# A graph network of four layers on one core: the finished 128 x 12,544 tile is stored by seven transfers instead of one

## The chip, the cores and the metric

The kernel runs on one core of one Trainium2 chip. The metric is the device time of one execution in microseconds. Three runs of the kernel before gave 7161.84, 7172.09 and 7164.16 us; the median is 7164.16 us.

## What is computed

The input is a graph with 12,500 nodes of 64 features and 412,500 directed edges, sorted by target, each with a weight. Four layers follow one another, and each adds its result to the node features and normalizes every row:

```python
x = layernorm(x + mean over edges of ([x_dst, x_src - x_dst] @ W0.T + b0))            # EDGE
x = layernorm(x + tanh(sum over edges of norm(w) * (x @ W1)[src] + b1))              # GCN
x = layernorm(x + (segment_sum((x * deg**-0.5)[src], dst) @ W2) * deg**-0.5 + b2)     # NORM
n = segment_sum(w * x[src], dst)
x = layernorm(x + leaky((x + n) @ Wgc.T + bgc) + leaky((x * n) @ Wbi.T + bbi))        # BI
```

Every layer needs, for each target node, a sum over its sources. EDGE and NORM need the same unweighted sum pattern, GCN and BI the same weighted one.

## The kernel before, in words

The kernel turns the sparse sums into dense matrix products. The nodes are cut into T = 98 tiles of 128. For each target tile a matrix A of 128 source slots by 98 x 128 = 12,544 columns holds how often (EDGE: counts, bf16, 25,088 bytes a row, 3136 KB a tile) or with what weight (GCN: f32, 50,176 bytes a row, 6272 KB a tile) each source node stands at each target node. A first stage of some 300 us builds the edge table and the edge codes.

EDGE and GCN are loops over the 98 tiles, run by `sweep`: six tiles written out, then a hardware loop whose body holds six tiles (BODY = 6), then the rest written out. The instructions of TensorE for a body are far more than the loop of any other engine holds. For each tile, in 16 units (`UNITS`):

- VectorE makes one-hot rows from the codes (`hot`; lines 875, 878, and in GCN three products of line 887), four batches a tile, two buffers.
- TensorE multiplies one-hot rows into PSUM (`form`, line 1168), and in between multiplies the tile before by the node features (`main`, line 1146 in EDGE and 1150 in GCN), 98 products a tile.
- ScalarE copies each formed unit from PSUM into A (`evict`, line 584). A has two buffers in `big`; before it writes the first unit of tile t it waits until the products of tile t-1 and the store of tile t-2 have ended (`L[n].stored`, two semaphores, one for each buffer).
- SyncE (the queue SP) loads the codes two tiles ahead (line 423) once the one-hot rows of the tile are made, then waits for the last of the 16 evictions and stores A to DRAM (line 438): `counts_d` in EDGE, `weights_d` in GCN. In GCN every second tile has one more small store behind it (`planes_d`, line 444), for which VectorE waits two tiles later.

NORM and BI form nothing. They load the stored tiles again in halves (line 456; 12,544 bytes a row in NORM with six slots, 25,088 bytes a row in BI with four slots), and TensorE multiplies them (lines 1146 and 1150). They begin after the last stores have landed.

The transfers of SP, the transfers of ScalarE's queue and the loading of the engines' own instructions use the same 16 DMA engines. The profile lists them as separate queues: q1 is SP's, q10 ScalarE's, q8 the instructions.

Of the kernel before, what the change touches and what calls it, by code (L numbers as in the profile page):

```python
# [19 lines left out]
EDGE, GCN, NORM, BI = range(4)  # L20
# [54 lines left out]
def dense(nc, flag, x, src, dst, edge_weight, w0, b0, w1, b1, w2, b2, w_gc, b_gc, w_bi, b_bi, out):  # L75
    V, D = x.shape
    E = src.shape[0]
    T = -(-V // P)
# [12 lines left out]
    NP = NB // PB  # L91
    CW = 5 * SLOTS * 2
    S3 = 3 * D
    AW = T * P
    assert T == 2 * NB and NB == NP * PB and T % BODY == 2 and 0 < REST < SLOTS and 0 < MORE < P
    assert T <= P and (T * P - 1) >> 8 < NB and D == SLOTS

# [6 lines left out]
    with ExitStack() as ctx:  # L104
# [248 lines left out]
        L = []  # L353
# [39 lines left out]
        @block.sync  # L393
        def _(sp):
            sp.sem_inc(L[GCN].moved, 16)
            with nc.allow_non_contiguous_dma(reason="weights are transposed, biases repeated, last ones of rows"):
                sp.wait_ge(c_xpad, 1)
                sp.dma_start(X[:, 0:T - 1, :],
                             x[0:(T - 1) * P, :].rearrange("(t p) f -> p t f", p=P)).then_inc(c_x, 16)
                sp.dma_start(X[0:WT, T - 1, :], x[(T - 1) * P:V, :]).then_inc(c_x, 16)  # L400
                sp.wait_ge(c_lastpad, 1)
                ends = dst[0:MAIN * SLOTS].rearrange("(p k s) -> p k s", p=P, s=SLOTS)
                sp.dma_start(last[:, 0:KL], ends[:, :, SLOTS - 1]).then_inc(p_last, 16)
                ends = dst[MAIN * SLOTS:FULL * SLOTS].rearrange("(p s) -> p s", s=SLOTS)
                sp.dma_start(last[0:MORE, KL:KL + 1], ends[:, SLOTS - 1:SLOTS]).then_inc(p_last, 16)
                fill_table(sp, 1, dst)
                fill_table(sp, 0, src)

                for b in range(NP):
                    sp.wait_ge(g_dup, 2 * (b + 1))  # L410
                    sp.wait_ge(g_w3, b + 1)
                    sp.dma_start(codes_d[2 * PB * b:2 * PB * (b + 1), :, :].rearrange("t p c -> p t c"),
                                 cbuf[:, :, :, :, :].rearrange("p t k s e -> p t (k s e)")).then_inc(g_stored, 16)

                for n in (EDGE, GCN):
                    used = 2 if n == EDGE else 5
                    A = A_c if n == EDGE else A_w
                    store = counts_d if n == EDGE else weights_d
                    if n == EDGE:
                        sp.wait_ge(g_stored, 16 * NP)  # L420

                    def load_codes(k_tile, s):
                        sp.dma_start(codes[s][:, 0:used, :, :].rearrange("p k s e -> p (k s e)"),
                                     codes_d[bass.ds(k_tile, 1), :, 0:used * 2 * SLOTS].rearrange("a p c -> (a p) c")
                                     ).then_inc(L[n].codes[s], 16)

                    if n == GCN:
                        sp.wait_ge(L[EDGE].hot, T * BATCHES)
                    load_codes(0, 0)
                    load_codes(1, 1)  # L430

                    def step_of(st):
                        if st.within(0, T - 2):
                            sp.wait_ge(L[n].hot, st.lin(BATCHES, BATCHES))
                            load_codes(st.lin(1, 2), st.j % 2)
                        if st.within(0, T):
                            sp.wait_ge(L[n].evicted, st.lin(UNITS, UNITS))
                            sp.dma_start(tile_of(store, st),
                                         A[st.j % 2].rearrange("p t d -> p (t d)")).then_inc(L[n].stored[st.j % 2], 16)
                        if n == GCN:  # L440
                            q = st.pair(4, PAIRS)
                            if q is not None:
                                sp.wait_ge(L[n].plane3, q + 1 + n * PAIRS)
                                sp.dma_start(planes_d[:, bass.ds(q * 2, 2), :],
                                             plane_st[:, :, :, :].rearrange("p t k c -> p t (k c)")
                                             ).then_inc(L[n].moved, 16)
                    sweep(sp, TURNS, T + 7, step_of)

                for n in (NORM, BI):
                    count = 6 if n == NORM else 4  # L450
                    slots = slots_c if n == NORM else slots_w
                    store = counts_d if n == NORM else weights_d

                    def load_half(st, h):
                        s = (2 * st.j + h) % count
                        sp.dma_start(slots[s].rearrange("p t d -> p (t d)"),
                                     tile_of(store, st)[:, h * HALF * P:(h + 1) * HALF * P]
                                     ).then_inc(L[n].loaded[s], 16)

                    def step_of(st):  # L460
                        for h in (0, 1):
                            if st.within(3 if n == NORM else 2, T):
                                sp.wait_ge(L[n].half, st.lin(2, h - count + 1))
                            elif st.at(0) and h == 0:
                                if n == BI:
                                    sp.wait_ge(L[NORM].half, 2 * T)
                                else:
                                    sp.wait_ge(L[GCN].main, T)
                                    sp.wait_ge(L[GCN].stored[0], 16 * (T // 2))
                                    sp.wait_ge(L[GCN].stored[1], 16 * (T // 2))  # L470
                                    sp.wait_ge(L[GCN].moved, 16 * PAIRS + 16)
                                    sp.dma_start(planes[:, :, :], planes_d[:, :, :]).then_inc(planes_in, 16)
                            if st.within(0, T):
                                load_half(st, h)
                    sweep(sp, TURNS, T, step_of)
# [49 lines left out]
        def _(act):  # L525
# [45 lines left out]
            for n in (EDGE, GCN):  # L571
                A = A_c if n == EDGE else A_w

                def evict(st, u):
                    act.wait_ge(L[n].formed, st.lin(UNITS, u + 1))
                    if u == 0:
                        if st.within(2, T):
                            act.wait_ge(L[n].main, st.lin(1, -1))
                            act.wait_ge(L[n].stored[st.j % 2], st.turns(2, 16, 0))
                        elif n == GCN:  # L580
                            act.wait_ge(L[EDGE].main, T)
                            act.wait_ge(L[EDGE].stored[0], 16 * (T // 2))
                            act.wait_ge(L[EDGE].stored[1], 16 * (T // 2))
                    nc.scalar.activation(  # L584
                        A[st.j % 2][:, :, u * UNIT:(u + 1) * UNIT].rearrange("p t (c e) -> p t c e", e=2),
                        F[u % 2][:, :, :].rearrange("p e (c w) -> p w c e", w=P)[:, 0:T, :, :],
# [1102 lines left out]
```

## Time and profile before

| | |
|---|---|
| median of three runs | 7164.16 us |
| the profiled execution's own time | 7169.05 us |
| its span, first to last instruction | 7167.3 us |
| TensorE matmul busy | 5900.8 us, 82% |
| VectorE busy | 3516.9 us, 49% |
| ScalarE busy | 2728.5 us, 38% |
| mean granted TensorE clock | 0.922 of full speed |
| moved by the DMA engines | 1987.45 MB in 219,260 packets |
| EDGE, GCN, NORM, BI by the stretches below | 1631, 2865, 828 and 1533 us |

How to read it: busy time is the share of the span in which an engine has an instruction in work. "PEclk" is the TensorE clock that was granted, 1.00 is 2.4 GHz and 0.50 is 1.2 GHz. An entry `<- issue` in a view of waits is time in which an engine stood still and no semaphore, buffer or transfer of the program explains it. A packet in the DMA part is one contiguous row that one DMA engine moves: a store of a tile has 128 of them, eight on each of the 16 engines.

### The profile page before, as it was taken

To read this page: it belongs to the slowest core of one execution; us is meant where nothing else is said; L and a number is where in the kernel's file an instruction comes from. 1 tells how busy PE (TensorE), PEld (TensorE's weight loads), DVE (VectorE), ACT (ScalarE), POOL (GpSimd) and SP (SyncE) were. 2 spreads that over 40 slices of the span, in tenths; PEclk is the share of its full clock that TensorE was granted. 3 is DMA by queue.
4 is the path that set the end of the run, shared out by engine and by line. 5 is a ranking of instruction groups with operands and counts; after the bars stand their busy time and mean duration, and the time that the engine had idled before them with its cause. 6 is when DMAs were issued, how large, how long until landed. Compare 5 with 4: busy or idle time off the path is not lost.

```text
span 7167.3 us, 244005 instructions
## 1 busy us (share of the span) xinstructions
PE 5900.8 (82%) x109827; PEld 5318.3 (74%) x109827; DVE 3516.9 (49%) x6114; ACT 2728.5 (38%) x3811; POOL 120.5 (2%) x121
## 2 busy tenths in 40 slices
PE   4388888888888888888888888879999888888887
PEld 3376676667677777777777777769999878877787
DVE  5865565555667776766677776651111111111111
ACT  1477777777644444444444444440000000000000
POOL 3300000000000000000000000000000000000000
PEclk6699999999999999999999999989999999999999
DMA  6554444444455555555555555559999999999998
GB/s 138 200 210 188 203 203 186 196 192 203 190 238 225 237 230 229 238 227 225 225 225 230 238 230 234 225 226 420 398 397 396 373 428 418 419 420 425 420 419 367
DMA packets 219260, 1987.45 MB, mean 277 GB/s; under 512 B 91220, under 2 KB 138228, under 8 KB 142932
## 3 DMA queue, kind: packets, MB, share of 16 engines
q1 hardware_dynamic: 168432, 1946.27, 65.5%
q0 software_dynamic: 6272, 19.27, 0.9%
q8 instruction: 912, 14.94, 0.8%
q10 hardware_dynamic: 43619, 6.77, 0.6%
q14 instruction: 25, 0.20, 0.0%
HBM read 1004.06 MB, written 978.09 MB: 277 GB/s over the span
## 4 chain that ended last, share of the span: by engine, by line
PE 70%; DMA 12%; issue 11%; ACT 4%; DVE 2%; ACTq 1%; SPq 0%; DVEq 0%
PE main L1150 25%; PE main L1146 23%; PE form L1168 18%; DMA big<-weights 11%; ACT big L584 3%; PE turned_ps L1123 1%; PE mixed_ps L1142 1%; PE form L1090 1%; PE mixed_ps L1131 1%; ACT hot L549 0%; DVE hot L878 0%; PE form L1083 0%; DMA planes_d<-plane_st 0%; ACT L565 0%; DMA big<-counts 0%
## 5 line engine op out<-in xcount | busy, mean ns | idle before, releaser
L584 ACT ACTIVATE big<-form 128x784 bf16<-128x784 f32 (+1 forms) x3136 | 2434.9, 822 | 1869.5 <-PE form L1168 1857.7
L1168 PE MATMUL form<-hot 64*128 64x98 bf16 x50176 | 1571.2, 210 | 587.6 <-issue 401.6
L1168 PEld LDWEIGHTS form<-hot 64*128 64x128 bf16 x50176 | 1248.1, 97 | 923.7 <-issue 635.3
L875 DVE TENSOR_TENSOR hot<-iota_bf,code_tile 128x1568 bf16<-128x1568 bf16 x784 | 764.1, 975 | 1508.2 <-PE form L1168 1503.6
L1146 PE MATMUL main<-big 128*128 128x192 bf16 x16072 | 1475.3, 249 | 25.4 <-DMA big<-counts 21.7
L1150 PE MATMUL main<-big,XS 128*64 128x128 f32 x19208 | 1319.2, 289 | 183.8 <-issue 183.8
L1150 PE MATMUL main<-big,X 128*64 128x128 f32 x19208 | 1181.6, 283 | 249.9 <-DMA big<-weights 148.3
L1146 PEld LDWEIGHTS main<-big 128*128 128x128 bf16 x16072 | 1310.2, 99 | 88.2 <-issue 27.6
L1150 PEld LDWEIGHTS main<-big,X 128*64 128x64 f32 x19208 | 1116.6, 143 | 295.1 <-issue 143.7
L1150 PEld LDWEIGHTS main<-big,XS 128*64 128x64 f32 x19208 | 1126.5, 144 | 262.2 <-issue 204.1
L887 DVE TENSOR_TENSOR hot<-hot,code_tile 128x1568 bf16<-128x1568 bf16 x1176 | 1100.1, 968 | 0.0
L878 DVE TENSOR_TENSOR hot<-iota_bf,code_tile 128x2048 bf16<-128x2048 bf16 x784 | 954.9, 1218 | 0.0
L848 DVE COPY msum<-main 128x128 f32<-128x128 f32 x196 | 56.5, 288 | 984.8 <-PE main L1150 984.8
L565 ACT ACTIVATE rstd<-spread 128x2 f32<-128x2 f32 x196 | 39.5, 201 | 1203.9 <-DVE spread L832 1203.3
L629 ACT ACTIVATE cat_t<-turned_ps 128x256 f32<-128x256 f32 x49 | 18.8, 383 | 1049.4 <-PE turned_ps L1123 1049.4
L843 DVE TENSOR_REDUCE sm<-main 128x64 f32<-128x192 f32 x196 | 69.5, 355 | 635.3 <-PE main L1146 635.3
L1146 PE MATMUL main<-big,hot 128*128 128x192 bf16 x3136 | 264.0, 246 | 0.0
L1146 PEld LDWEIGHTS main<-big,hot 128*128 128x128 bf16 x3136 | 259.2, 98 | 0.0
L1056 DVE TENSOR_TENSOR cat<-X,mixed_ps 128x128 f32<-128x128 f32 x49 | 14.1, 288 | 315.1 <-PE mixed_ps L1142 315.1
L518 POOL DMA_INDIRECT big<-edge_table,index x98 | 116.8, 1192 | 137.5 <-DMA edge_table<-pad 69.5
L1101 PE MATMUL form<-ident,big 128*128 128x128 f32 x49 | 12.3, 428 | 119.0 <-DVE hot L733 119.0
L1101 PEld LDWEIGHTS form<-ident,big 128*128 128x128 f32 x49 | 9.5, 223 | 121.4 <-DVE hot L733 107.2
(143 smaller groups left out, 1751.8 us busy)
## 6 DMA issues: line engine op xcount, KB each, us to landing
weights<-big SPq DMA_DIRECT2D x98, 6272.0 KB, 18.4
big<-weights SPq DMA_DIRECT2D x196, 3136.0 KB, 23.3
counts<-big SPq DMA_DIRECT2D x98, 3136.0 KB, 10.8
big<-counts SPq DMA_DIRECT2D x132, 1568.0 KB, 8.6
hot<-counts SPq DMA_DIRECT2D x64, 1568.0 KB, 8.4
codes<-hot SPq DMA_DIRECT2D x7, 2240.0 KB, 9.4
code_tile<-codes SPq DMA_DIRECT2D x98, 160.0 KB, 2.2
code_tile<-codes SPq DMA_DIRECT2D x98, 64.0 KB, 2.4
```

What stands on the lines that cost most here:

```text
L518: pool.indirect_dma_start(G[s][:, k, :, :].rearrange("p a b -> p (a b)"), None, table[:, :, :].rearrange("r a b -> r (a b)"), bass.Indirec ...
L584: nc.scalar.activation(A[st.j % 2][:, :, u * UNIT:(u + 1) * UNIT].rearrange("p t (c e) -> p t c e", e=2), F[u % 2][:, :, :].rearrange("p e ...
L875: nc.vector.tensor_tensor(cells(one_hi[par]), lanes(T), against(1, T), ALU.is_equal).then_inc(L[n].hi_hot, 1)
L878: low = nc.vector.tensor_tensor(cells(one_lo[par]), lanes(P), against(0, P), ALU.is_equal)
L887: weigh = nc.vector.tensor_tensor(cells(one_w[par][k]), cells(one_hi[par]), against(2 + k, T), ALU.mult)
L1090: mixed = nc.tensor.matmul(wide(1)[:, t * 2 * D:(t + 1) * 2 * D], xt_b[:, t * P:(t + 1) * P], w0_cat[:, :], start=True, stop=True)
L1123: turned = nc.tensor.matmul(E0[0:rows, t * P:(t + 1) * P], tile[:, t, :], ident[:, :], start=True, stop=True)
L1131: mixed = nc.tensor.matmul(E1[:, at + t * D:at + (t + 1) * D], xt[:, t * P:(t + 1) * P], weight, start=True, stop=True)
L1142: summed = nc.tensor.matmul(E1[:, t * D:(t + 1) * D], msum[:, t, :], fold[:, :], start=True, stop=True)
L1146: return nc.tensor.matmul(M[par][:, 0:S3], tile, planes[:, hi, :], start=(hi == 0), stop=(hi == T - 1))
L1150: return nc.tensor.matmul(M[par][side:side + D, 0:P], source[:, hi, :], tile, start=(hi < 2), stop=(hi >= T - 2))
L1168: formed = nc.tensor.matmul(F[u % 2][:, e, c * P:c * P + T], one_lo[par][rows, col, :], marks[rows, col, :], start=(k == 0), stop=(n == ED ...
```

## The change

The tile's 12,544 columns are cut into seven parts of 1792 columns (3584 bytes a row in EDGE, 7168 in GCN). SP waits for the last eviction once, as before, and then issues seven transfers one behind the other, each over all 128 rows of one part; source, destination and the bytes moved are the same. Each transfer adds 16 to the same semaphore, so that a whole store now adds 112, and the three places that wait for stores count in steps of 112.

```diff
+    STORES = 7
+    STORED = 16 * STORES
+    PART = AW // STORES
@@ SP, EDGE and GCN
                             sp.wait_ge(L[n].evicted, st.lin(UNITS, UNITS))
-                            sp.dma_start(tile_of(store, st),
-                                         A[st.j % 2].rearrange("p t d -> p (t d)")).then_inc(L[n].stored[st.j % 2], 16)
+                            for c in range(STORES):
+                                part = slice(c * PART, (c + 1) * PART)
+                                sp.dma_start(tile_of(store, st)[:, part],
+                                             A[st.j % 2].rearrange("p t d -> p (t d)")[:, part]
+                                             ).then_inc(L[n].stored[st.j % 2], 16)
@@ SP, before the loads of NORM
-                                    sp.wait_ge(L[GCN].stored[0], 16 * (T // 2))
-                                    sp.wait_ge(L[GCN].stored[1], 16 * (T // 2))
+                                    sp.wait_ge(L[GCN].stored[0], STORED * (T // 2))
+                                    sp.wait_ge(L[GCN].stored[1], STORED * (T // 2))
@@ ScalarE, evict, first unit of a tile
-                            act.wait_ge(L[n].stored[st.j % 2], st.turns(2, 16, 0))
+                            act.wait_ge(L[n].stored[st.j % 2], st.turns(2, STORED, 0))
                         elif n == GCN:
                             act.wait_ge(L[EDGE].main, T)
-                            act.wait_ge(L[EDGE].stored[0], 16 * (T // 2))
-                            act.wait_ge(L[EDGE].stored[1], 16 * (T // 2))
+                            act.wait_ge(L[EDGE].stored[0], STORED * (T // 2))
+                            act.wait_ge(L[EDGE].stored[1], STORED * (T // 2))
```

On SP, in the body of EDGE's loop, a tile before the change is one load of codes and one store (`ISA` and `REGISTER_ALU` compute addresses; line 423 loads the codes, 438 stores):

```order
L434 REGISTER_ALU
L423 ISA
L423 DMA code_tile<-codes 128x256
L437 REGISTER_ALU
L438 DMA counts<-big 128x12544
```

and after it (lines 426 and 443 are the same two statements):

```order
L437 REGISTER_ALU
L426 ISA
L426 DMA code_tile<-codes 128x256
L440 REGISTER_ALU
L443 DMA counts<-big 128x1792 x7
```

The one store became seven with a seventh of the width; the load of codes stands where it stood. In the body of GCN's loop, where the small store of planes stands behind the tile's, SP has before the change:

```order
L423 ISA [waits hot_1]
L423 DMA code_tile<-codes 128x640
L437 REGISTER_ALU
L438 DMA weights<-big 128x12544 [waits evicted_1]
L443 REGISTER_ALU
L444 ISA [waits plane3]
L444 DMA planes_d<-plane_st 128x384
```

and after it:

```order
L426 ISA [waits hot_1]
L426 DMA code_tile<-codes 128x640
L440 REGISTER_ALU
L443 DMA weights<-big 128x1792 [waits evicted_1]
L443 DMA weights<-big 128x1792 x6
L449 REGISTER_ALU
L450 ISA [waits plane3]
L450 DMA planes_d<-plane_st 128x384
```

Only the first of the seven waits; the store of planes now stands behind seven transfers. TensorE, VectorE and ScalarE have the same instructions in the same order.

## Rows read from the trace of the kernel before

**Rows 1.** The four layers as stretches: busy us (instructions) by engine, PEclk, DMA share, GB/s

```profile
310.00:1941.00 1631.00, 1367.38 (x22412) 1135.03 (x22412) 945.81 (x1513) 1218.07 (x1700) 0.00 (x0) 0.94 0.48 199
1941.00:4806.00 2865.00, 2357.30 (x57408) 2098.86 (x57408) 2008.85 (x2905) 1389.90 (x1854) 0.00 (x0) 0.92 0.55 230
4806.00:5634.00 828.00, 799.17 (x9617) 797.62 (x9618) 154.97 (x657) 29.05 (x104) 0.00 (x0) 0.98 0.96 387
5634.00:7167.00 1533.00, 1270.97 (x19806) 1198.52 (x19803) 193.16 (x796) 29.25 (x100) 0.00 (x0) 0.93 0.98 415
```

**Rows 2.** The page's chain that ended last, by engine

```profile
PE 70%; DMA 12%; issue 11%; ACT 4%; DVE 2%; ACTq 1%; SPq 0%; DVEq 0%
```

**Rows 3.** TensorE's waits in EDGE (first) and GCN: total us, times, longest

```profile
PE form L1168 <- issue: 139.4, 28, 7.0
...
PE form L1168 <- issue: 262.2, 91, 6.7
PE main L1150 <- issue: 183.8, 97, 2.9
```

**Rows 4.** TensorE in order of time in a GCN tile: start us, us, instructions

```profile
3011.47 0.56 PE L1168 MATMUL form<-hot 64*128 64x98 bf16 x18
3015.01 1.41 PE L1168 MATMUL form<-hot 64*128 64x98 bf16 x30 [2.97 <-issue]
3016.35 2.66 PE L1150 MATMUL main<-big,XS 128*64 128x128 f32 x28
3018.94 1.21 PE L1168 MATMUL form<-hot 64*128 64x98 bf16 x48
3020.08 1.31 PE L1150 MATMUL main<-big,XS 128*64 128x128 f32 x20
3022.41 0.33 PE L1150 MATMUL main<-big,XS 128*64 128x128 f32 x2 [1.02 <-issue]
```

**Rows 5.** The page's instruction queue: packets, MB, share of 16 engines

```profile
q8 instruction: 912, 14.94, 0.8%
```

**Rows 6.** GCN, DMA queues from 3015.01 to 3020.00, then 3020.00 to 3020.10

```profile
q1 hardware_dynamic: 46, 1.66, 78.2%
...
q8 instruction: 1, 0.02, 58.2%
```

**Rows 7.** BI: TensorE's block from 5845.53 on; DMA queues from 5849.85 to 5849.95

```profile
5845.53:5852.99 7.46, 7.46 (x132) 7.17 (x130) 1.97 (x7) 0.00 (x0) 0.00 (x0) 1.00 1.00 426
...
q8 instruction: 1, 0.02, 66.8%
```

**Rows 8.** NORM: TensorE's block from 4857.44; DMA queues 4857.44 to 4859.10, 4859.10 to 4859.30

```profile
4857.44:4867.95 10.51, 10.51 (x130) 10.51 (x129) 3.06 (x13) 0.51 (x2) 0.00 (x0) 1.00 1.01 424
...
q1 hardware_dynamic: 68, 0.70, 100.1%
...
q8 instruction: 1, 0.02, 33.4%
```

**Rows 9.** TensorE at a turn of EDGE's loop, in order of time

```profile
1086.08 0.35 PE L1168 MATMUL form<-hot 64*128 64x98 bf16 x7 [3.60 <-issue]
1092.84 0.59 PE L1168 MATMUL form<-hot 64*128 64x98 bf16 x9 [6.41 <-issue]
```

**Rows 10.** Four us in GCN before the stall of rows 4, and four behind it

```profile
3008.00:3012.00 4.00, 4.00 (x108) 3.50 (x105) 4.00 (x8) 1.54 (x2) 0.00 (x0) 1.00 1.24 527
3015.00:3019.00 4.00, 3.99 (x62) 3.67 (x63) 2.54 (x5) 3.02 (x4) 0.00 (x0) 0.59 0.94 401
```

**Rows 11.** The page's DMA issues: count, KB each, median us to landing

```profile
weights<-big SPq DMA_DIRECT2D x98, 6272.0 KB, 18.4
...
counts<-big SPq DMA_DIRECT2D x98, 3136.0 KB, 10.8
big<-counts SPq DMA_DIRECT2D x132, 1568.0 KB, 8.6
```

## The prediction

> **What bounds the kernel now.** I first read the four layers as stretches [rows 1]: EDGE and GCN take 4496 of 7167 us, and these alone store tiles. TensorE is busy for 1367 of 1631 us and 2357 of 2865 us there, VectorE for 946 and 2009; the DMA engines work half of the time. So the stores look cheap: 6272 KB land in 18.4 us [rows 11], and a GCN tile takes 2865/98 = 29.2 us. Nobody waits for a store. The chain of waits says what the rest is: TensorE 70%, and 11% "issue", a stop that no semaphore explains [rows 2]. TensorE's waits put it at 139.4 us in EDGE and 262.2 + 183.8 = 446 us in GCN [rows 3].
>
> The order of time shows what such a stop is. TensorE stops at 3012.03, resumes at 3015.01, stops again at 3021.39 and resumes at 3022.41 [rows 4]. Between the two stops stand 30 + 28 + 48 + 20 = 126 matmuls with as many weight loads, some 256 instructions. The instruction queue moved 14.94 MB in 912 packets, 16.4 KB each [rows 5], that is, one packet for such a block. And the packet of the next block is seen: none from 3015.01 to 3020.00, one at 3020.00 to 3020.10 [rows 6], and 2.4 us later TensorE goes on. So the load of a block starts only after TensorE has entered the block before it, and here it started 5.0 us late. I counted on from these stops in steps of 256 instructions and found the same delay at other borders. In BI, where 25 KB rows are loaded without a pause, it is 5849.85 - 5845.53 = 4.3 us [rows 7]. In NORM, where 12.5 KB rows are loaded without a pause (q1 at 100.1%), it is 4859.10 - 4857.44 = 1.7 us [rows 8]. GCN's store has 50 KB rows. The DMA engine is as full in the last two as in a store; what differs is the length of a row. All stops of over 1 us that I looked up in both layers lie within a store or at a turn of the loop. The store is therefore not waited for, but it holds up TensorE's instructions.
>
> The Trainium skill ("Runtime: NRT & Kernel Launch", Instruction fetch mechanics) says the same of the blocks: 16 KiB, 256 instructions, the next fetched while one executes, a branch breaking the sequence; "mostly hidden", which this trace does not bear out.
>
> **The change part by part.** The bytes are the same. A row becomes 7168 bytes in GCN and 3584 in EDGE, 98 x 6 more transfers of 128 rows in each layer.
>
> Delay of a block. With the 2.4 us from the packet's start to the next matmul, the time from one border to the next possible one is 5.0 + 2.4 = 7.4 us at 50 KB, 4.3 + 2.4 = 6.7 us at 25 KB and 1.7 + 2.4 = 4.1 us at 12.5 KB. The new rows are shorter than all three. By the nearest row it is 4.1 us, and it can't fall below 2.4 us plus a fraction; I take 3.7 us. From above the bound is 6.7 us, if the 1.7 us of NORM had another reason.
>
> GCN, ordinary blocks. A tile has 57,408 x 2/256/98 = 4.6 blocks [rows 1], and 2357 us over 98 x 4.6 blocks is 5.2 us each, so at 3.7 us nothing stops. The 15 turns of the loop stay: the first block behind a turn must be loaded in any case (3.1 us in GCN, estimated like EDGE's 3.6 us [rows 9]), and the second is needed before the first is used up. In EDGE that second one took 1092.84 - 1086.08 = 6.8 us, stop 6.4 us. In GCN some 50 matmuls stand ahead of it, which at the low clock (62 in 4 us [rows 10]) last some 2 to 3 us, I take 2.1; at 3.7 us it leaves 1.6 us. What stays in GCN is 15 x (3.1 + 1.6) = 70 us, and what goes is 446 - 70 = 376 us.
>
> GCN, the clock. Before the stop of rows 4 the granted clock was 1.00 (2.4 GHz) and 108 matmuls fell in 4 us; behind it it was 0.59, mostly the 1.2 GHz level, and 62 fell [rows 10]. A mean of 0.92 [rows 1] means (1 - 0.92) x 2 x 2865 = 458 us at the low level. About 150 us belong to the 15 turns, by the clock of the turn that I looked at; the rest belongs to single stops of over 2.4 us, and goes with them. Up to half of 308 us is then given back; I take 110 us, because some of that time TensorE was standing.
>
> EDGE. Its blocks take over 7 us and hide even 6.7 us; only the turns stop, 139.4 us in 28 waits. The second stop falls from 6.4 to 3.7 - 0.35 = 3.3 us: 15 x 3.1 = 46 us. With a shorter low clock behind it (at 0.94, some 190 us in all) I add 14: 60 us.
>
> What hides the new costs. SP issues a store in 0.34 us; with the address instruction each, seven take some 3 to 4 us of a queue that otherwise waits for evictions, and its next wait ends some 9 us later, since the codes are loaded once three quarters of the next tile's one-hot rows are made. The first part leaves as early as the whole store did. Landing: two sizes give (18.4 - 10.8) us for 3136 KB, so 3.2 us are fixed and 7.6 us are per 3136 KB [rows 11]. NORM moves 387 GB/s in transfers of 1568 KB that land after 8.6 us each and lie over one another, so transfers on one queue don't pay the fixed part in turn. I count the landing at +0.5 us. ScalarE needs the buffer one whole tile later: in EDGE (1631 - 15 x 9.6)/98 = 15.2 us against 10.8, in GCN 24 us (the new tile) against 18.4. That cover of 4 us is what the change may use up; beyond it each microsecond costs 98 us a layer. The wait for the first eviction has nothing new behind it but the store of planes, for which VectorE waits two tiles later. The ends of EDGE and GCN keep their chains: after the last store of GCN the small store still waits behind 6272 KB.
>
> Next bound. GCN then needs 24.2 us a tile, VectorE 2009/98 = 20.5 us and ScalarE 14. VectorE is not late at the mean, but with two buffers it is the next one. NORM and BI load the same rows as before: nothing.
>
> Sum: 376 + 110 + 60 = 546 us. From the profiled execution's 7169 us that leaves 6623; the median of the runs is 5 us lower: 6618 us. I say 6620.
>
> **Where the skill speaks against the change.** The rows: NORM's 1568 KB transfers reach 387 GB/s [rows 1], and their pieces are three and a half times EDGE's 448 KB. The Trainium skill ("DMA: Bandwidth & Descriptors", Rules for kernel authors) advises 1 MiB or more a transfer and to join small ones; by its fit for another kind of queue, 2.0 us + bytes/436e3, an estimate for seven of EDGE's parts in turn is 21 us, where the layer's period is 15.2 us. Rival C is that case, priced from rows. The trace shows no such small hardware-queue store; by overlap the sum above stands. The same page (Queues, rings and completion order) has the engine change rings only between packets of some 9 to 17 descriptors. By that, a block would wait for the rest of a store's eight rows, and a part would set it free at each of seven ends; the trace has it enter after 5.0 us in the midst of a store of 15 us, so it is not so strict.
>
> **Rivals.**
> A. The delay hardly depends on the row. For it: from 50 to 25 KB it falls only from 5.0 to 4.3 us, and a straight line from there has 3.6 us at no length. Against it: 1.7 us in NORM. Then a border to border time is 3.7 + 2.4 = 6.1 us, and a GCN block of 5 us still stops for 1.1 us. Of the 376 us some 200 go; the stops are too short to lower the clock mostly, 70 us; EDGE 15. About 6880 us.
> B. The change doesn't reach the instructions at all: the seven transfers lie in the ring together, and the block waits for a share of bytes, whatever the cut. For it: the same bytes are queued at the same time. Against it: the same NORM rows, where several loads are queued. 7160 us.
> C. Slower: the seven parts pay the fixed 3.2 us in turn. EDGE lands after 7 x (7.6/7 + 3.2) = 30 us, GCN after 7 x (15.2/7 + 3.2) = 37.6 us; ScalarE's first eviction then waits for the store, and a tile takes these times: 98 x (30 - 16.6) + 98 x (37.6 - 29.2) = 2140 us more, 9300 us. It decides against the gain as soon as the landing passes the new period by 5 us. Against it: NORM's overlapping loads. For it: no row of a cut store.
>
> **How the numbers follow.** Forecast 0.76, A 0.13, B 0.06, C 0.05. The forecast's own range is 6540 (all 154 us of clock, 2.9 us a block) to 6740 (no clock given back and VectorE late here and there). To hold 8 in 10 with A in view the range is 6530 to 6890. No change here means within 0.2%, or 14 us, about what this kernel's measurement can tell. Faster: forecast, A and a sixth of B, 0.90; same 0.05; slower 0.05.
>
> **What would show it.** TensorE's "issue" waits in GCN fall from 446 to 60 to 90 us, and all that are left stand at the 15 turns; the clock of that stretch rises to 0.97 or so, and its length falls to some 2380 us. EDGE falls to 1570 us, its second stop at a turn to some 3.3 us. NORM and BI stay within a few us. In a store the next block's packet starts within 2 us of TensorE's entry. ScalarE has no wait for the tile it stored. The packets rise by 98 x 2 x 128 x 6 = 150,528. If the delay is still over 3 us, A is right; if ScalarE waits for landings, C; if the "issue" waits stand as they were, B, and my step from row length to delay is wrong.

## The result

| | before | after |
|---|---|---|
| median of four runs, us | 7163.0 (7160.48 to 7172.09) | 7075.98 (7075.39 to 7082.17) |
| span of the profiled execution, us | 7167.3 | 7080.4 |
| mean granted clock | 0.922 | 0.928 |

The ratio is 0.9878, with a 95% interval of 0.9861 to 0.9895. The kernel became 87 us faster, not 546, and its time lies outside the range of 6530 to 6890 us. The sign is the forecast one; the size is a sixth of it.

For the stretches I now take the borders that the kernel itself sets, SP's first load of codes or tiles of each layer. First EDGE and GCN before (the columns are those of [rows 1]):

```profile
294.40:1923.90 1629.50, 1364.69 (x22434) 1130.20 (x22435) 949.50 (x1502) 1227.68 (x1710) 0.00 (x0) 0.94 0.48 197
1923.90:4822.80 2898.90, 2373.40 (x57537) 2112.74 (x57534) 2023.31 (x2957) 1395.93 (x1867) 0.00 (x0) 0.92 0.55 228
```

and the four layers after:

```profile
295.00:1886.40 1591.40, 1371.00 (x22505) 1138.30 (x22506) 950.04 (x1504) 1226.83 (x1711) 0.00 (x0) 0.95 0.53 204
1886.40:4737.00 2850.60, 2359.24 (x57466) 2094.70 (x57463) 2022.84 (x2955) 1394.89 (x1866) 0.00 (x0) 0.93 0.58 231
4737.00:5548.20 811.20, 793.81 (x9604) 793.40 (x9604) 147.52 (x625) 24.61 (x96) 0.00 (x0) 0.99 0.97 394
5548.20:7080.00 1531.80, 1276.76 (x19797) 1205.14 (x19796) 193.13 (x796) 29.29 (x100) 0.00 (x0) 0.93 0.98 415
```

EDGE lost 38 us and GCN 48 us; NORM and BI stayed (812.2 and 1532.2 before by the same borders). TensorE's waits in EDGE and then in GCN, to be held against [rows 3]:

```profile
PE form L1174 <- issue: 103.2, 28, 4.2
...
PE form L1174 <- issue: 268.2, 111, 5.3
PE main L1156 <- issue: 138.0, 96, 3.0
```

In GCN 446 us of stops became 406, in 207 stops instead of 188. In EDGE 139.4 became 103.2. The page's chain [rows 2] tells the same, "issue" 10% where it was 11%:

```profile
PE 71%; DMA 12%; issue 10%; ACT 4%; DVE 2%; ACTq 1%; SPq 0%; DVEq 0%
```

A place that answers to [rows 4] is this, TensorE in a GCN tile at about the same time:

```profile
3007.12 0.44 PE L1156 MATMUL main<-big,XS 128*64 128x128 f32 x4
3008.93 1.53 PE L1156 MATMUL main<-big,XS 128*64 128x128 f32 x24 [1.37 <-issue]
3010.40 1.21 PE L1174 MATMUL form<-hot 64*128 64x98 bf16 x48
3011.54 1.75 PE L1156 MATMUL main<-big,XS 128*64 128x128 f32 x28
3013.22 0.69 PE L1174 MATMUL form<-hot 64*128 64x98 bf16 x24
3014.24 0.22 PE L1174 MATMUL form<-hot 64*128 64x98 bf16 x2 [0.32 <-ACT big L590]
3016.43 1.08 PE L1174 MATMUL form<-hot 64*128 64x98 bf16 x22 [1.97 <-issue]
```

24 + 48 + 28 + 24 + 2 = 126 matmuls stand between two stops again. The DMA queues from 3008.93 to 3014.00, and from 3014.00 to 3014.10:

```profile
q1 hardware_dynamic: 328, 2.12, 102.8%
...
q1 hardware_dynamic: 4, 0.03, 68.6%
q8 instruction: 1, 0.02, 57.6%
```

The block's packet started at 3014.02, 5.1 us after TensorE entered the block before it. With 50 KB rows it had been 5.0 us [rows 6]; the rows are 7 times shorter and the delay is the same. It is not this place alone: over all blocks of GCN that TensorE entered from a stop while a store was moving, the median is 5.05 us before (32 blocks) and 5.06 us after (94). That overturns the forecast.

### The profile page after: what moved, and what is told of

Read it like the earlier page. It is cut to its first block, busy times and chain, and to the rows that moved or that the text cites. A ratio compares the mean times of both kernels' runs of the same rounds, so it can differ in the third digit from the quotient of the medians.

```text
span 7080.4 us, 246441 instructions
## 1 busy us (share of the span) xinstructions
PE 5898.8 (83%) x109827; PEld 5315.0 (75%) x109827; DVE 3517.0 (50%) x6114; ACT 2726.7 (39%) x3811; POOL 120.5 (2%) x121
## 2 busy tenths in 40 slices
DMA packets 388605, 1987.54 MB, mean 281 GB/s; under 512 B 110035, under 2 KB 157043, under 8 KB 337363
## 3 DMA queue, kind: packets, MB, share of 16 engines
q0 software_dynamic: 6272, 19.27, 0.9%
## 4 chain that ended last, share of the span: by engine, by line
PE 71%; DMA 12%; issue 10%; ACT 4%; DVE 2%; ACTq 1%; SPq 0%; DVEq 0%
PE main L1156 25%; PE main L1152 24%; PE form L1174 18%; DMA big<-weights 11%; ACT big L590 3%; PE turned_ps L1129 1%; PE mixed_ps L1148 1%; PE form L1096 1%; PE mixed_ps L1137 1%; ACT L571 1%; ACT hot L555 1%; DVE hot L884 0%; PE form L1089 0%; DMA big<-counts 0%; DVE big L723 0%
## 5 line engine op out<-in xcount | busy, mean ns | idle before, releaser
L524 POOL DMA_INDIRECT big<-edge_table,index x98 | 116.8, 1191 | 138.5 <-DMA edge_table<-pad 65.7
```

The source lines that it names most:

```text
L524: pool.indirect_dma_start(G[s][:, k, :, :].rearrange("p a b -> p (a b)"), None, table[:, :, :].rearrange("r a b -> r (a b)"), bass.Indirec ...
```

## The experiments

**How the delay is counted.** Counting in steps of 256 instructions from TensorE's stops gives the borders of its blocks. The delay is the time from entering a block to the start of the next packet on q8. The table holds medians over the borders at which a store's rows were being moved, by my counting, with the number of borders. Which borders are taken in moves the upper medians (4.4 to 5.2 us) by up to 0.5 us and those of EDGE by up to 0.9 us, so the order of the first four rows is not shown; the step in GCN from 4.55 down to 2.6 and 2.3 is far larger.

| store | rows, bytes | one row takes, ns | 16 rows, us | delay, us (n) |
|---|---|---|---|---|
| before, GCN | 50,176 | 1859 | 29.7 | 5.19 (102) |
| before, EDGE | 25,088 | 931 | 14.9 | 4.75 (65) |
| e2, EDGE / GCN | 12,544 | 472 | 7.6 | 4.40 (68) / 4.58 (154) |
| after, GCN | 7168 | 275 | 4.4 | 4.55 (176) |
| after, EDGE | 3584 | 141 | 2.3 | 2.53 (82) |
| e3, GCN | 3584 | 141 | 2.3 | 2.28 (300) |
| e3, EDGE | 1792 | 75 | 1.2 | 1.60 (102) |
| e6, GCN | 1792 | 75 | 1.2 | 1.22 (338) |
| e5, GCN, 64 rows a transfer | 7168 | 315 | 5.0 (8 rows: 2.5) | 2.63 (379) |

With no tile transfer in flight the delay is 0.5 to 1.3 us. (Behind a stop in EDGE it is longer even so, 3.3 us at the median before and 4.6 us in e4; why is open.)

**What the counting hides.** A counted border is the start of a matmul, and matmuls wait in line: at the turn at 5825.79 in BI, before the change, TensorE's branch had been taken while 18 matmuls of the turn it left still started, until 5826.9. So where TensorE crosses a border without a stop, the block was entered earlier than counted, and the delay comes out too short. Behind a stop nothing is in line, and the entry is seen. The medians of such seen entries in GCN are 5.05 us before (32), 5.21 in e2 (79), 5.06 after (94), 2.91 in e5 (49), 2.74 in e3 (14), 2.03 in e6 (10), and 1.1 to 1.3 us with no tile transfer in flight. The borders crossed without a stop have 4.00 us in e2 and 3.85 us after, 1.2 us less than the seen ones; in e3, e5 and e6 they have 0.4 to 0.8 us less, and only before the change no less (5.22). The turns are a second measure without counting, from TensorE's going on behind the first stop to the packet that ends the second:

| at the turns, us (medians of 10 to 14) | before | e2 | after | e5 | e3 | e6 | e4, hardly any store |
|---|---|---|---|---|---|---|---|
| GCN | 5.42 | 4.54 | 3.98 | 2.82 | 2.28 | 1.48 | 0.68 |
| EDGE | 5.06 | 3.71 | 2.37 | | 1.55 | | 0.61 |

All three measures agree on the large step between after and e3, and on the order below it. They differ on whether seven parts shortened the delay in GCN at all (5.19 to 4.55, 5.05 to 5.06, 5.42 to 3.98).

A transfer of 128 rows has 8 rows on each DMA engine, so 16 rows are two transfers. The theory W of the texts that follow is that a block's packet waits for what the engine has already taken on, some two transfers' share, up to a limit of 4.4 to 5.2 us. e2's text still counts it in rows (16) or bytes (110 KB); e5 was made to tell rows from transfers. The forecast's theory was that the length of the row sets it. All kernels are edits of the kernel after, in which the number of transfers is a pair, (EDGE, GCN).

### e1: which layer the 87 us came from

```diff
-    STORES = 7
+    STORES = (1, 7)
```

> GCN's stores in seven parts (7168-byte rows), EDGE's whole. In the trace of the changed kernel EDGE became about 45 us shorter and GCN about 41 us. If the layers are independent, this has GCN's gain alone: about 7120 us. If the gain of GCN came from EDGE (clock, or an earlier start), it stays at 7160.

Measured: 7125.21 us, ratio 0.9938 (0.9921 to 0.9954). EDGE is 1630.4 us long as before, GCN 2858.2, as after within 8 us. The two layers' gains are separate and add up: 38 and 41 to 48 us.

### e2: rows as in NORM

```diff
-    STORES = 7
+    STORES = (2, 4)
```

Both layers now store rows of 12,544 bytes, the rows for which I had read 1.7 us in NORM.

> EDGE's stores in two parts, GCN's in four: 12,544-byte rows in both, as NORM loads them. Theory R (my prediction): the length of a row sets how late TensorE's next block of instructions starts; 12.5 KB rows delayed it by 1.7 us in NORM, so it is 1.7 us here, the stops in GCN vanish, about 6650 us. Theory W: a block waits behind what the DMA engine has already taken on, some 16 rows or some 110 KB, whichever is less (3584-byte rows 2.5 us, 7168-byte rows 4.8, 25 KB rows 4.7, 50 KB rows 5.2), and NORM's delay is short only because its loads are issued one at a time with little behind them. Then 12.5 KB rows delay by 4 to 5 us here and the time is 7110 to 7165 us.

Measured: 7144.36 us (six runs, 7130.93 to 7152.29; the profiled one is the fastest of them), ratio 0.9968 (0.9955 to 0.998). EDGE and GCN:

```profile
294.30:1895.60 1601.30, 1361.26 (x22437) 1129.79 (x22438) 949.74 (x1504) 1227.03 (x1710) 0.00 (x0) 0.95 0.49 201
1895.60:4785.20 2889.60, 2368.76 (x57534) 2106.33 (x57531) 2023.00 (x2957) 1394.85 (x1867) 0.00 (x0) 0.93 0.56 229
```

GCN lost 9 us and EDGE 28. By the forecast's own step, 1.7 us for a 12,544-byte row, the whole would have taken 6650 us. The delay is 4.4 to 4.6 us as counted, and 5.2 us where the entry is seen. A store with rows of this length holds a block up about as long as one with 50 KB rows, so the length of the row does not set the delay here.

### e3: fourteen transfers

```diff
-    STORES = 7
+    STORES = (14, 14)
```

> Fourteen parts in both layers: 3584-byte rows in GCN, 1792-byte rows in EDGE. Theory W: 16 rows are now 57 KB in GCN, the delay falls from 4.8 to about 2.6 us as it did in EDGE with rows of that length, TensorE's blocks of 5 us hide it, GCN's issue waits fall from 404 to under 150 us, about 6720 us. EDGE falls by another 15 us. A theory in which only the bytes queued count has 7076 us as with seven parts.

Measured: 6615.62 us, ratio 0.9229 (0.9214 to 0.9245), clock 0.945. EDGE and GCN:

```profile
294.60:1869.10 1574.50, 1367.57 (x22526) 1136.28 (x22527) 950.09 (x1505) 1226.90 (x1711) 0.00 (x0) 0.96 0.58 206
1869.10:4271.30 2402.20, 2229.39 (x57444) 1993.11 (x57443) 2019.78 (x2955) 1391.29 (x1866) 0.00 (x0) 0.97 0.72 274
```

TensorE's waits in EDGE (first) and in GCN:

```profile
PE form L1175 <- issue: 89.9, 28, 3.5
...
PE form L1175 <- issue: 79.0, 38, 3.4
```

GCN's stops fell from 406 us after the change to 79; no stop on `main` is left. Of the 448 us that GCN lost against after, 327 are stops and 130 are TensorE's own busy time at the higher clock; the time came out 104 us under the text's 6720. A block in the midst of a store: TensorE entered it at 2807.86, and the DMA queues from there to 2809.84, then to 2809.94, are:

```profile
q1 hardware_dynamic: 237, 0.77, 101.5%
...
q8 instruction: 1, 0.02, 58.2%
```

2.0 us, with the DMA engines as full as in the rows of after. This is the effect that the change was forecast to have, at half of its row length: a block of some 5 us hides 2.3 + 2.4 us, and it does not hide 4.55 + 2.4.

### e4: hardly any store

```diff
+                                if not (st.fixed() and st.i == 0):
+                                    part = slice(0, P)
```

From the second turn of a loop on, only the first 128 columns of a tile are stored, in one transfer; NORM and BI load tiles of the first turn again and again, as many bytes as ever.

> Leaves out most of the store: from the seventh tile on only 128 of 12,544 columns are stored, in one transfer, and NORM and BI load the first six stored tiles again and again. What the stores cost TensorE's instruction loads in all: both theories have only the stops at the 15 turns of each loop left, EDGE about 60 us and GCN about 480 us shorter, 6600 us.

Measured: 6595.84 us, ratio 0.9204 (0.9188 to 0.9219).

```profile
295.30:1854.50 1559.20, 1360.83 (x22431) 1127.88 (x22432) 949.49 (x1502) 1226.33 (x1709) 0.00 (x0) 0.95 0.06 21
1854.50:4248.60 2394.10, 2230.85 (x57540) 1999.55 (x57537) 2020.46 (x2957) 1390.69 (x1868) 0.00 (x0) 0.97 0.09 31
```

All that stores can cost by holding up TensorE is 7167 - 6596 = 571 us; 87 of them went with seven transfers, 551 with fourteen. The bytes alone were not the price, since e3 stores every byte and is 20 us behind.

### e5: seven widths, each in two transfers of 64 rows

```diff
+    STORES = (14, 7)
...
+                                for rows in (slice(0, P),) if n == EDGE else (slice(0, P // 2), slice(P // 2, P)):
+                                    sp.dma_start(tile_of(store, st)[rows, part],
```

In GCN the row has 7168 bytes as after, and the number of transfers is 14 as in e3. What is counted tells rows from transfers.

> EDGE in fourteen parts; GCN in seven parts of width, each part as two transfers of 64 rows: 7168-byte rows, but four rows a DMA engine in a transfer in place of eight. If what a block of instructions waits behind is counted in rows (16), the delay in GCN stays at the 4.6 us of the seven whole parts, the GCN stretch at about 2850 us, in all 7065 us. If it is counted in transfers (two, which were 16 rows in the fourteen-part kernel), it is eight rows, the delay falls to some 2.6 us, the stretch to some 2400 us, in all 6620 us. If bytes alone count, the delay stays at 4.6 us too.

Measured: 6765.91 us, ratio 0.9438 (0.9422 to 0.9453). GCN:

```profile
1871.50:4424.20 2552.70, 2262.96 (x57441) 2012.55 (x57440) 2025.38 (x2954) 1394.96 (x1866) 0.00 (x0) 0.96 0.90 258
```

298 us less than after with rows of the same length. The delay fell from 4.55 to 2.63 us, the time of 8 rows (2.5), so the unit is two transfers and not 16 rows. The time is nearer to the 6620 us of that reading than to the 7065 us of the two others, but it missed it by 146 us. GCN is 150 us longer than in e3: 60 us are stops on "issue" (138.5 against 79.0), 31 are waits for ScalarE (90.7 against 59.7), 26 waits for VectorE (28.6 against 10.0 on one-hot rows, 15.6 against 8.5 on the sum), 34 TensorE's busy time. A row of 7168 bytes took 315 ns at the median instead of 275, and one in ten took 561 ns or more; why half of the partitions at a time make some rows twice as slow is open. The Trainium skill ("DMA: Bandwidth & Descriptors", Rules for kernel authors) says "Don't bother" of two transfers to disjoint halves of the partitions, since both spread over the same DMA engines. For bandwidth this run agrees, and the halves even cost some: the DMA engines were busy for 0.90 of the time, against 0.72 in e3 with the same bytes. For another queue that has to get in between it does not.

### e6: 28 transfers in GCN

```diff
+    STORES = (14, 28)
```

> EDGE in fourteen parts, GCN in 28 (1792-byte rows), against fourteen in both. With 16 rows taken on the delay falls from 2.3 to about 1.5 us, as in EDGE with rows of this length. The ordinary blocks hide 2.3 us already, so only the second stop at the 15 turns gains, 0.8 us each, 12 us, unless SP, which then issues 28 transfers a tile and blocks while the queue is full, is late with the codes. 6600 to 6620 us; over 6650 us if SP has become the bound.

Measured: 6592.5 us (6587.95 to 6594.43), ratio 0.9198 (0.9183 to 0.9214), the best of the kernels that store and load everything, and 8 us below the text's range. GCN:

```profile
1870.60:4242.30 2371.70, 2215.74 (x57445) 1986.30 (x57444) 2019.19 (x2955) 1389.10 (x1866) 0.00 (x0) 0.97 0.78 278
```

TensorE's stops in GCN:

```profile
PE form L1175 <- issue: 52.0, 19, 3.2
```

A GCN tile takes 24.2 us. All stops of over 0.8 us with an instruction packet ahead of them stand within 15 us behind one of the 15 turns of the loop, here and in e3; the forecast had 70 us for them, and 79 (e3) and 52 us are left. Below a delay of 2.3 us little is to be had: GCN is another 30 us shorter, the median 23 us.

### e7: the loads of BI cut in seven

From e3; each of BI's loads of 3136 KB becomes seven transfers with rows of 3584 bytes.

```diff
+                        pieces = 1 if n == NORM else 7
+                        wide = HALF * P // pieces
+                        for c in range(pieces):
+                            sp.dma_start(slots[s].rearrange("p t d -> p (t d)")[:, c * wide:(c + 1) * wide],
```

> Fourteen parts in both layers, and BI's loads in seven parts each (3584-byte rows in place of 25,088). The delay in BI falls from 4.2 to about 2.4 us and its issue stops at turns from 100 us to some 60 us. But BI is bound by its loads (DMA share 0.98), and a 3584-byte row takes 141 ns where 1/7 of a 25,088-byte row is 133 ns, 6% more. The loss outweighs the gain: BI from 1532 to 1580-1620 us, in all 6660 to 6700 us. If the stops bounded BI rather than the loads, it gets 40 us shorter.

Measured: 6695.53 us, ratio 0.9344 (0.9329 to 0.936), 80 us slower than e3, all of it in BI. BI of e3, then of this kernel:

```profile
5083.40:6616.00 1532.60, 1265.66 (x19796) 1194.05 (x19796) 192.94 (x796) 29.26 (x100) 0.00 (x0) 0.94 0.98 415
```

```profile
5078.10:6690.00 1611.90, 1317.30 (x19797) 1242.38 (x19796) 192.81 (x796) 29.25 (x100) 0.00 (x0) 0.91 1.01 394
```

BI keeps the DMA engines full, and with short rows they move 394 GB/s instead of 415: 1532.6 x 415/394 = 1614 us. The length of BI is its bytes by the rate. The forecast fall of the delay to 2.4 us didn't come: at the second stops of the turns, where TensorE's entry is seen, the packet followed after 3.94 us, and in e3 after 4.29 us (14 each). So loads do not follow the stores' rule; why is open.

### e8 and e9: NORM

Both from e3. In e8 SP waits once and issues both halves of a NORM tile; in e9 it loads whole tiles with rows of 25,088 bytes.

```diff
+                            if n == NORM and st.within(3, T):
+                                if h == 0:
+                                    sp.wait_ge(L[n].half, st.lin(2, 1 - count + 1))
```

> Fourteen parts in both layers; in NORM SP issues the two halves of a tile together and no longer one at a time, so that more is queued behind one another. Theory W: NORM's short delay (1.7 us at 12,544-byte rows, where a store with the same rows had 4.6 us) came from the little that was queued when the block was asked for. Then delays of 3 to 5 us now stand among NORM's nine borders. If loads of this row length are simply not in the way, all stay under 2.3 us. Time within 10 us of the fourteen-part kernel.

```diff
+                        if n == NORM:
+                            if h == 0:
+                                whole = region(big if s < 4 else hot, s % 4 * HALF * P // 2, [T, P], BF16)
+                                sp.dma_start(whole.rearrange("p t d -> p (t d)"),
+                                             tile_of(store, st)).then_inc(L[n].loaded[s], 16)
```

> Fourteen parts in both layers; NORM loads whole tiles in one transfer each (25,088-byte rows in place of 12,544). If NORM's short delay of 1.7 us hangs on its row length, it rises towards the 4.2 us that BI has at this length. If it hangs on NORM waiting for TensorE and not for its loads, it stays under 2.3 us. Time within 15 us of the fourteen-part kernel.

Measured, one execution each: 6616.72 and 6610.22 us, the time of e3. The delay that my counting gives in NORM is 1.58 us in e8 and 2.1 us (1.35 to 2.89) in e9, from 9 borders each. That NORM has a short delay because little is queued ahead was my explanation after e3, and it falls. In e8, where more is queued, the count did not rise, and in e9 it rose by 0.4 us, where with 25 KB rows, two at a time, some 4 us should have stood there.

What is left is the reading itself. NORM has no stop on "issue", so every one of its borders is counted and none is seen, and its matmuls are slow (130 in 10.5 us [rows 8]), so that those in line take longest here. The end of NORM shows by how much this is off. There nothing is in flight, and counted back from BI's first turn a border lies at 5630.79; the block's packet started at 5629.83, that is, 1.0 us ahead of the counted entry, and 0.6 to 1.0 us ahead in eleven other kernels. Seen entries with nothing in flight have the packet 1.1 to 1.3 us behind them. So the counting in NORM is some 2 us short, and an estimate of its real delay from these two numbers is 1.7 + 2.1 = 3.8 us in the kernel before, 3.7 in e8 and 4.2 in e9: about what BI's seen entries have. By this the 1.7 us of [rows 8] was a miscount. This rests on the traces at hand; no kernel was made that stops in NORM, which would show the entry itself.

NORM has only these 9 borders because its loop is never loaded again. Its 1,190 TensorE instructions a turn needed no loading, while BI's 2,444 are loaded at every turn; the queues from 4933.5 to 5619 in the kernel before hold no instruction packet:

```profile
q1 hardware_dynamic: 24498, 273.07, 99.1%
```

### e10: BI with half of its bytes

From e3; every second load of BI takes only 128 of its 6272 columns, so part of BI's products are made of stale columns.

```diff
+                        part = HALF * P if n == NORM or h == 0 else P
```

> Fourteen parts in both layers; leaves out most of every second load of BI (128 of 6272 columns), the others keep their 25,088-byte rows. The DMA engines are then some half idle in BI and TensorE is its bound. If BI's delay of 4.2 us comes from a queue that is always backed up, it falls to about 2 us even where such rows are in flight; if a 25 KB load holds a block up by itself, it stays near 4 us there. BI falls from 1532 to 1250-1350 us.

Measured, one execution: 6380.89 us. BI:

```profile
5080.50:6379.20 1298.70, 1196.91 (x19796) 1152.36 (x19796) 192.63 (x796) 29.25 (x100) 0.00 (x0) 0.96 0.65 252
```

TensorE's waits in BI were, in e3 and then here:

```profile
PE main L1157 <- DMA big<-weights: 154.4, 103, 10.5
PE main L1157 <- issue: 100.0, 28, 5.4
```

```profile
PE main L1158 <- issue: 79.5, 14, 6.4
PE main L1158 <- DMA big<-weights: 10.3, 1, 10.3
```

BI shortens by 234 us. 144 us of it are waits for loads, 69 us are TensorE's own busy time (a clock of 0.96 instead of 0.94), and only 20 us are stops on "issue". So BI waits for its bytes above all, as e7 says. Second stops at turns are gone here, so the delay is counted only: 2.6 us where a load is in flight (78 borders) and 1.3 us where none is (21), against 2.5 us in e3 by the same count. Emptying the queue in between did not shorten it, so a load in flight holds a block up by itself. (The 4.2 us of the text are counted from the first stop of a turn, as in [rows 7], and are not comparable.)

### e11: too many transfers

```diff
+    STORES = (28, 28)
```

> 28 parts in both layers, against EDGE in fourteen. EDGE's rows become 896 bytes. SP issues one in 0.45 us at best, 28 are 12.6 us of EDGE's 15 us a tile, so the landing of a store comes close to the buffer's reuse. The second stop at a turn can gain 0.5 us, 8 us in all; if ScalarE now waits for the stores, EDGE grows by 1 us a tile or more. 6590 us, with 6690 us the price if the issue bounds it.

Measured: 6791.3 us, ratio 0.9476 (0.9461 to 0.9492). EDGE became slower than before the change, GCN stayed with e6. EDGE's stretch:

```profile
296.00:2077.20 1781.20, 1468.64 (x22540) 1213.28 (x22540) 953.00 (x1519) 1228.12 (x1715) 0.00 (x0) 0.88 0.57 183
```

SP in order of time in EDGE (start us, us, instructions):

```profile
901.13 16.09 SPq L444 DMA_DIRECT2D counts<-big  x28
917.48 0.36 SPq L427 DMA_DIRECT2D code_tile<-codes  x1
918.02 15.26 SPq L444 DMA_DIRECT2D counts<-big  x28
```

ScalarE's wait for the stores, from 310 to 2070 us, which no kernel before had:

```profile
ACT big L591 <- DMA counts<-big: 129.6, 56, 4.0
```

EDGE is 207 us longer than in e3: TensorE's waits for ScalarE rose by 106 us and its own busy time by 101 us, at a clock of 0.88 instead of 0.96. 28 issues take SP 15 to 16 us, and with the load of codes a tile takes it 918.02 - 901.13 = 16.9 us, where an EDGE tile of e3 takes 1574.5/98 = 16.1 us. A part lands 1.8 us after its issue, so the transfers are not what is late. SP has no pause left, and its queue sets the pace. The text's price for this case, 6690 us, was 100 us too low. In e3 fourteen issues took 8.3 us.

## Why the prediction was wrong

**What held.** The store is not waited for but holds up TensorE's blocks: e4 takes away the stores and with them 571 us, e3 keeps the bytes and gives back 551. Rival B, that a cut doesn't reach the instructions, fell by EDGE's delay of 2.53 us and by e3. But for seven parts in GCN it came nearest: there the stops stand almost as they were (406 of 446 us), and its 7160 us missed by 84 us, where my 6620 missed by 456. Rival C fell too. In EDGE and GCN after, ScalarE waits for TensorE (and 1.0 us for VectorE), never for a store, and the parts overlap:

```profile
weights<-big SPq DMA_DIRECT2D x686, 896.0 KB, 9.5
...
counts<-big SPq DMA_DIRECT2D x686, 448.0 KB, 4.7
```

The point at which a cut turns slower exists, as C said, but its price is SP's issues and not a fixed part of each landing (e11).

**The step that failed.** "What differs is the length of a row", and from it "By the nearest row it is 4.1 us ... I take 3.7 us". That is a delay of 1.3 us in both layers. Measured are 4.55 us in GCN and 2.53 us in EDGE, and 5.06 us in GCN where the entry is seen. A border to border time in GCN is then 7.0 to 7.4 us; my upper bound of 6.7 us was not high enough either. What sets the delay is how much an engine has to move in two transfers (e3, e5), up to about 5 us, and seven parts leave 4.4 us of it in GCN.

The step rested on [rows 8] alone. That row was misread in two ways. The 1.7 us is a counted entry in a layer without a stop, some 2 us short (e8 and e9); and e2 gives a delay of 4.4 to 4.6 us for stores with rows of just that length. The 4.3 us of [rows 7] is right in size, but its border isn't. I counted 256 instructions on from the first stop of the turn, and TensorE stops again 30 matmuls later, which shows the border to be there:

```profile
5832.06 3.67 PE L1150 MATMUL main<-big,X 128*64 128x128 f32 x30 [4.92 <-issue]
5837.54 0.48 PE L1150 MATMUL main<-big,X 128*64 128x128 f32 x2 [1.81 <-issue]
```

The next packet started at 5841.95, 4.4 us after that second stop. Of my other two points, 5.0 us at 50 KB already lay on the plateau of 4.4 to 5.2 us that the table shows, and 4.3 us at 25 KB just under it. Two of three points being nearly equal was the warning, and I let the third one decide.

**The terms, by the step that each rests on.** With e3 beside them, where the delay is 2.3 us:

| term | forecast | after | e3 |
|---|---|---|---|
| stops in GCN, 446 us before | -376 | -40 | -367 |
| TensorE's busy time in GCN (clock) | -110 | -14 | -144 |
| EDGE | -60 | -38 | -55 |
| median | -546 | -87 | -551 |

In e3 the two GCN terms make 511 us, and the stretch is 497 us shorter; some 14 us went to other waits. So the working behind the delay was sound, and only its input was wrong. That e3 lands on 6616 us, where I had said 6620, does not make the forecast for seven parts right. The clock term was bound to the stops: where stops stay, it stays low (0.92 to 0.93), where they go it rises to 0.97. The time at the 1.2 GHz level in GCN was 453 us before, 386 after and 152 in e3, where all of it stands at the two ends of the layer and behind the turns; the 458 and 150 us of the forecast were read rightly.

**Rival A** said that the delay hardly depends on the row and gave 6880 us. In GCN it does hardly change (5.19 to 4.55 us), and still A missed by 196 us, because it took a delay of 3.7 us from a straight line through two points. With 4.55 us in it, a GCN block of 5 us stops for 2 us instead of 1.1. Its other half, that the row hardly matters, is wrong from 3584 bytes down.

**EDGE's turns.** The forecast for the second stop was 3.3 us. At the turn that answers to [rows 9] the two stops are:

```profile
1065.57 0.35 PE L1174 MATMUL form<-hot 64*128 64x98 bf16 x7 [3.18 <-issue]
1069.74 0.58 PE L1174 MATMUL form<-hot 64*128 64x98 bf16 x9 [3.83 <-issue]
```

6.41 became 3.83. The mechanism was right and the size off, since the second packet came 1.9 us after TensorE had gone on (2.4 us at the median of the turns) where I had 1.3. All EDGE stops fell by 36 us, and I had 46.

**The packets.** Forecast +150,528; measured 388,605 - 219,260 = 169,345. The rest is 98 x 2 x 6 x 16 = 18,816: each further transfer also brings 16 packets for its semaphore, one on each DMA engine, which I had left out. Such a packet takes 9 ns.

**Costs on SP.** I had 3 to 4 us for seven issues. The row is:

```profile
3000.68 7.94 SPq L443 DMA_DIRECT2D weights<-big  x7
```

Taken one by one they are 0.33, 0.37, 0.86, 1.22, 1.19, 1.58 and 1.81 us: from the third on an issue is held up, I think by the transfers ahead of it. It is hidden, since the load of codes came at 3017.04, but it is twice what I wrote, and it is what ends the game in e11.

## What to carry to other kernels

If TensorE stops on "issue" while transfers of another queue run, look at the start of the packets on the instruction queue. A store should be cut so that two of its transfers take a DMA engine less time than a block of TensorE's work leaves free (here 2.3 us was short enough and 4.4 us was not, nothing between was tried; that is rows of 3584 bytes at 128 rows a transfer, and half as many rows of 7168 bytes gave less), and no finer than SP can issue in the time of a tile. And a bound "by the nearest row" needs a second row of the same kind: a load is not a store, and a number that two others contradict is first counted again. A border that is counted on through matmuls in line is not a border that is seen: take the delay where the engine had stopped.

## What the runs showed of the hardware

- An instruction block's packet waits behind about two transfers' share on its DMA engine, until that share exceeds 4.4 to 5.2 us: 1.22, 2.28, 2.63 and 4.55 us as counted (2.03, 2.74, 2.91 and 5.06 us from seen entries) for shares of 1.2, 2.3, 2.5 and 4.4 us, but 4.6 (5.2) us for 7.6 and 5.2 (5.05) us for 29.7. The Trainium skill ("DMA: Bandwidth & Descriptors", Queues, rings and completion order) has an engine drain a whole packet of typically 9 to 17 descriptors before it changes rings. A transfer here is 8 rows and a semaphore on each engine, 9 descriptors, and below 5 us the runs agree with a wait of about two such packets. Above it they don't: 5.2 us is a third of one 50 KB transfer's 15 us on an engine. That the unit is two transfers fits with SP, whose third issue in a row is the first that takes long. What sets the limit is open.
- A row's time for its length: 1859 ns for 50,176 bytes, 931 for 25,088, 275 for 7168, 141 for 3584 and 75 for 1792; the rate of BI falls from 415 to 394 GB/s with rows of 3584 bytes.
- Loads of tiles hold a block for 3.9 to 4.4 us at either row length (seen entries in BI, before, e3 and e7). No run here separates the direction of a transfer from what else differs in BI.
- A loop of 1,190 TensorE instructions (NORM) runs 15 turns without an instruction packet; one of 2,444 (BI) is loaded again at each turn, and TensorE stops twice there, 101.4 us in 28 stops before the change. What size between them is the limit was not tried.
- 28 stores of 112 KB take SP 15 to 16 us to issue, 14 of 224 KB take 8.3 us, and 7 of 896 KB take 7.9 us.
